# A routed expert layer in a decoder kernel: the second token half is routed at the first expert tile, and ScalarE weights the results

## Chip, cores and metric

The kernel runs on one core of a Trainium2 chip. The metric is the device time of one execution in microseconds (us); lower is better.

## What is computed

Two decoder layers over 4 x 256 tokens of width 128, each sublayer preceded by a layer norm and added to x: a scan, block attention over a context (the cross phase), a layer of 8 experts of which each token takes 2, rotary attention, attention with box features, and a chain of three products. The change touches the end of the cross phase and the expert layer:

```python
x = x + _L0_xattn_ref(_layernorm(x, axis=-1), ctx_1024, ctx_1024, ...)
x = x + _L0_ffn_ref(_layernorm(x, axis=-1), L0_ffn_gate_w, L0_ffn_w1, L0_ffn_w2)

def _L0_ffn_ref(x, gate_w, w1, w2):
    gate_probs = softmax(einsum('bnd,de->bne', x, gate_w))
    top_k_probs, top_k_idx = top_k(gate_probs, 2)
    top_k_weights = top_k_probs / sum(top_k_probs)
    comb = sum(one_hot(top_k_idx, E) * top_k_weights[..., None], axis=2)
    h = gelu(einsum('bnd,edf->benf', x, w1))
    expert_out = einsum('benf,efd->bend', h, w2)
    return einsum('bne,bend->bnd', comb, expert_out)
```

## The kernel before

**Blocks.** Each phase is a block in which every engine has its own in-order program; a block ends when all engines have ended theirs, and the next begins behind it. Engines wait for each other on semaphores only. SyncE issues plain loads and stores, GpSimd the indirect ones.

**The expert layer.** Tokens are kept in eight tiles of 128, in two halves of four tiles. A half is routed as a whole. Its normalised rows z are made (two tiles on VectorE, two on ScalarE), transposed by TensorE, and copied to zT. The logits are a small product (`route_logits_tensor`, L1396). VectorE picks the two best experts (`route_pick_vector`, L1430), TensorE counts tokens per expert (`route_counts_tensor`, L1404), VectorE turns the counts into slots (`route_slots_vector`, L1452) and, after ScalarE's exponential of the gap (`route_odds_scalar`, L1501), into shares (`route_shares_vector`, L1472), and finds out which expert owns which tile of slots (`route_owners_vector`, L1482). ScalarE copies z into rows to be sent (`route_rows_scalar`, L1493). GpSimd scatters these rows by slot to DRAM, eight indirect DMAs per half, one per choice and tile (`route_scatter_pool`, L1506). SyncE waits for all eight and loads the slots of the half back, sorted by expert, in four loads (`load_slots`, L1518). A half fills 15 tiles of 128 slots, 30 in all.

**The expert block (`moe_phase`, L1533).** For tile j TensorE makes the hidden product (`hidden(j)`, L1674, 4 chunks, 8 matmul instructions), ScalarE applies Gelu (L1641), TensorE makes the expert product (`expert(j)`, L1683), one tile behind the hidden one. Slot rows are first transposed in chunks of 1, 2, 4, 4 and 4 tiles per half (`transpose_chunk`, L1656, one PSUM bank), which ScalarE copies out (`copy_chunk`, L1627). VectorE copies the weights of the tile's expert into a ring of four (`copy_weights`, L1388) and multiplies each result by its share (L1599); GpSimd stores the result by an indirect DMA (L1581). The four loads back of the combined rows are SyncE's (L1571), and VectorE adds them to x (`add_half`, L1591). Chunk n+1 is transposed right after the hidden product of the first tile of chunk n, also from the first half into the second.

**Where the halves are routed.** Half 0 is routed inside the cross phase, in its last batch. That phase follows a list of items (`narrow_plan`, L746) that all engines walk: S and M are scores and maxima, X a score product whose exponential ScalarE takes, P the product with the values, T the transposes of a finished result, which VectorE mixes (`mix`, L1096), U the transposes of z, L the logits and C the counts of the router. `ROUTE_AT` (L743) says behind which of the last batch's eight X items U, L and C stand. Most items share a ring of three PSUM bank pairs (`Ring`, L709): an item waits until the item three places earlier has been read. GpSimd then issues its eight scatters and SyncE the four loads, still in the cross block. Half 1 is routed in the expert block: z at tile 2, logits at tile 4, counts at tile 6; its scatters stand in GpSimd's queue ahead of the eighth result store (`ROUTED_BY`, L1528).

## Time and profile before

| | before |
|---|---|
| median of 3 runs | 629.4 us (628.1 to 633.17) |
| profiled execution | 632.81 us |
| its span | 631.0 us |
| TensorE busy | 502.7 us (80%) |
| VectorE busy | 381.8 us (61%) |
| ScalarE busy | 266.3 us (42%) |
| GpSimd busy | 130.6 us (21%) |
| mean granted TensorE clock | 0.915 of full speed |

The page gives the busy time of each engine and, in 40 slices of 15.8 us, where it lies. The two lines below are TensorE's and GpSimd's (each digit is a tenth of a slice). Slices 9 and 10 hold the end of the cross phase, 11 to 16 the expert block. The first half of slice 13 is thin for TensorE:

```profile
PE   4966668887395696447689978799899999999794
POOL 2580000000526545400000025307201500000000
```

Spans of GpSimd are rough. An engine's idle time costs only where something on the path to the end waits for it. In rows of the trace, L12 is line 12 of the kernel, "<-" after an instruction's names is what it reads, and the bracket at the end is the idle time before it and what ended it.

### The profile page before, as it was taken

Reading aid. Unit: us, or ns where it says so; the run is one execution under the profiler, and the core shown is the slowest. Engines: PE = TensorE matmul, PEld = TensorE weight load, DVE = VectorE, ACT = ScalarE, POOL = GpSimd, SP = SyncE. Lnnn points to the kernel's source line nnn. Section 1 sums busy time; section 2 is a strip of 40 time slices with the busy share of each in tenths; the row PEclk is TensorE's granted clock in tenths of the full one; section 3 lists DMA queues with packets and bytes.
Section 4 is the critical chain, followed back from the end, with each engine's and each line's share of the span. In section 5 each row is a group of like instructions: output and inputs, shape, how many; then the busy total and the mean of one; then the engine's idle time right before and its main releaser. Section 6 shows DMA issues by size and latency. Waiting matters only on the chain. (4 is left out here: it accounts for less than half of the span.)

```text
span 631.0 us, 11681 instructions
## 1 busy us (share of the span) xinstructions
PE 502.7 (80%) x4654; PEld 355.9 (56%) x4658; DVE 381.8 (61%) x849; ACT 266.3 (42%) x371; POOL 130.6 (21%) x134
## 2 busy tenths in 40 slices
PE   4966668887395696447689978799899999999794
PEld 3844425544295696324345455585587668657562
DVE  6375796887565265577768547366626644662644
ACT  3554454667262132145457743363147125323112
POOL 2580000000526545400000025307201500000000
PEclk9998687999699799687789988899999999999999
DMA  9200000410321331660000011005501630360001
GB/s 288 98 0 1 2 0 3 188 80 3 98 83 39 102 100 47 218 114 1 2 1 3 1 34 34 1 2 122 78 1 68 67 33 3 93 73 1 2 1 34
DMA packets 29001, 33.39 MB, mean 53 GB/s; under 512 B 3412, under 2 KB 25588, under 8 KB 28628
## 3 DMA queue, kind: packets, MB, share of 16 engines
q1 hardware_dynamic: 27188, 28.62, 18.3%
q0 software_dynamic: 1472, 3.03, 1.4%
q10 hardware_dynamic: 288, 1.00, 0.5%
q8 instruction: 38, 0.62, 0.4%
q14 instruction: 15, 0.12, 0.1%
HBM read 24.19 MB, written 10.44 MB: 55 GB/s over the span
## 5 line engine op out<-in xcount | busy, mean ns | idle before, releaser
L2187 DVE SCALAR_TENSOR_TENSOR box_e<-ps,box_e 128x512 f32<-128x512 f32 x64 | 41.0, 685 | 44.0 <-PE ps L2057 44.0
L2136 ACT ACTIVATE box_e<-ps 128x1024 f32<-128x1024 f32 x32 | 32.8, 1024 | 60.2 <-PE ps L2041 59.7
L1047 ACT ACTIVATE cross_e<-ps 128x1024 f32<-128x1024 f32 x32 | 32.7, 1022 | 30.6 <-PE ps L971 30.5
L2172 DVE TENSOR_REDUCE box_top<-ps 128x4 f32<-128x1024 f32 x32 | 38.5, 1215 | 10.2 <-PE ps L2025 10.0
L1047 ACT ACTIVATE rotary_e<-ps 128x1024 f32<-128x1024 f32 x32 | 32.8, 1024 | 27.0 <-PE ps L971 26.5
L1142 DVE TENSOR_REDUCE rotary_top<-ps 128x4 f32<-128x1024 f32 x32 | 37.9, 1219 | 6.2 <-PE ps L953 5.6
L1142 DVE TENSOR_REDUCE cross_top<-ps 128x8 f32<-128x1024 f32 x32 | 37.7, 1220 | 5.6 <-PE ps L953 5.1
L2123 ACT ACTIVATE box_factors<-ps 128x512 f32<-128x512 f32 x16 | 9.6, 597 | 74.6 <-PE ps L2076 74.6
L2025 PE MATMUL ps<-box_k,box_q 64*128 64x256 f32 x256 | 36.6, 413 | 2.8 <-DVE box_top L2172 2.5
L2036 PE MATMUL ps<-box_q,box_k 64*128 64x256 f32 x256 | 35.8, 399 | 0.7 <-DVE box_top3T L2176 0.5
L2057 PE MATMUL ps<-box_sums,box_pairs 42*128 42x128 f32 x512 | 35.3, 278 | 0.9 <-DVE box_e L2187 0.9
L1674 PE MATMUL ps<-slot_columns,tile_weights 128*128 128x128 f32 x240 | 34.2, 290 | 0.2 <-issue 0.2
L2057 PEld LDWEIGHTS ps<-box_sums,box_pairs 42*128 42x128 f32 x512 | 31.1, 187 | 5.5 <-issue 5.4
L2025 PEld LDWEIGHTS ps<-box_k,box_q 64*128 64x128 f32 x256 | 23.4, 195 | 17.1 <-issue 7.0
L1683 PE MATMUL ps<-tile_weights,hidden 128*128 128x128 f32 x240 | 32.6, 281 | 0.0
L1641 ACT ACTIVATE hidden<-ps 128x512 f32<-128x512 f32 x30 | 17.9, 597 | 33.5 <-PE ps L1674 33.4
L1674 PEld LDWEIGHTS ps<-slot_columns,tile_weights 128*128 128x128 f32 x240 | 31.6, 206 | 0.5 <-issue 0.4
L1514 POOL DMA_INDIRECT slots<-token_rows,slot_index x8 | 8.0, 1003 | 111.7 <-DVE token_rows L1479 109.6
L2089 PE MATMUL ps<-box_e,box_v 128*64 128x256 f32 x256 | 30.6, 383 | 0.0
L1393 DVE COPY tile_weights<-expert_weights 128x1024 f32 x30 | 21.2, 709 | 15.2 <-issue 9.0
L1683 PEld LDWEIGHTS ps<-tile_weights,hidden 128*128 128x128 f32 x240 | 30.1, 197 | 0.0
L221 PE MATMUL ps<-const,z 128*128 128x128 f32 x48 | 10.7, 358 | 23.5 <-DVE z L169 22.9
(303 smaller groups left out, 1087.1 us busy)
## 6 DMA issues: line engine op xcount, KB each, us to landing
expert_weights<-in_experts SPq DMA_DIRECT2D x1, 4096.0 KB, 13.4
box_pairs<-pair_features SPq DMA_DIRECT2D x64, 64.0 KB
pair_features<-late_box_feat SPq DMA_DIRECT2D x3, 1024.0 KB, 3.9
wide<-in_wide SPq DMA_DIRECT2D x4, 512.0 KB, 5.4
slots<-in_empty_slots SPq DMA_DIRECT2D x2, 975.0 KB, 12.1
late_box_rows<-in_box_rows SPq DMA_DIRECT2D x3, 512.0 KB, 4.9
box_pairs<-size_waves SPq DMA_DIRECT2D x16, 80.0 KB
pair_features<-early_box_feat SPq DMA_DIRECT2D x1, 1024.0 KB, 5.1
```

The source lines that it names most:

```text
L1047: act.activation(n.e[:, r % 4, :, :].rearrange("p g c -> p (g c)"), k.ps[:, bank:bank + 2, :].rearrange("p a c -> p (a c)"), ACT.Exp, scal ...
L1142: ins = dve.tensor_reduce(out, k.ps[:, bank:bank + 2, :].rearrange("p r (h a c) -> p (r h) a c", h=2, a=kinds), AX_X, ALU.max)
L1393: dve.tensor_copy(m.w[j % WEIGHT_RING][:, :], m.experts[:, bass.ds(column, 2 * F)]).then_inc(m.w_copied, 1)
L1674: mm = pe.matmul(k.ps[:, HIDDEN_BANKS[n], tile(c)], m.w[j % WEIGHT_RING][:, tile(c)], slotT[:, tile(j)], start=True, stop=True)
L1683: mm = pe.matmul(k.ps[:, OUT_BANKS[j % len(OUT_BANKS)], 0:D], h[:, j % len(HIDDEN_BANKS), tile(c)], m.w[j % WEIGHT_RING][:, F + c * D:F + ...
L2025: mm = pe.matmul(k.ps[:, bank + h % 2, j // 2 * S:j // 2 * S + S], q2[r, h // 2, tile(item[2])], k2[r, h // 2, :], start=True, stop=True)
L2036: pe.matmul(k.ps[:, bank + h % 2, j // 2 * S:j // 2 * S + S], k2[r, h // 2, tile(item[2])], q2[r, h // 2, :], start=(j < 2), stop=False, s ...
L2057: mm = pe.matmul(out[:, :, j, :], pairs[at, u % 2, NG4 * item[3] + j, :], sums[at, NG4 * item[3] + j, :], start=True, stop=True)
L2089: mm = pe.matmul(k.ps[DK * side:DK * side + DK, 6 + n % 2, c % 2 * S:c % 2 * S + S], v2[:, b % 2, kb, h, :], e[:, (KB * b + kb) % 3, h, :] ...
L2136: ins_ = act.activation(e[:, (KB * b + item[2]) % 3, 4 * item[3]:4 * item[3] + 4, :].rearrange("p (c a) q -> p a c q", a=2), k.ps[:, bank: ...
L2172: ins_ = dve.tensor_reduce(top[:, t, 4 * item[3]:4 * item[3] + 4].rearrange("p (c a) -> p a c", a=2), k.ps[:, bank:bank + 2, :].rearrange( ...
L2187: ins_ = dve.scalar_tensor_tensor(out=part, in0=k.ps[:, G_BANK + 2 * (n % 2) + r, :] .rearrange("p (h q) -> p h q", h=H), scalar=1e-6, in1 ...
```

## The change

- The cross phase walks its last batch in another order: U, L and C stand behind the X items 1, 2 and 5 (they stood behind 2, 4 and 6), and the two T items of the batch before behind 5 and 6 (1 and 3). ScalarE takes the odds one X earlier.
- Six of half 0's eight scatters stay in the cross block. The other two are the first of GpSimd's instructions in the expert block, and the four loads of half 0 are SyncE's first there.
- In the expert block z and zT of half 1 are made ahead of everything else; its logits are taken at tile 0, its counts at tile 3, its scatters stand ahead of the third result store.
- The multiplication of each result by its share moves from VectorE to ScalarE, behind the Gelu of the next tile. VectorE's loop is left with the copies of weights and the router's steps; `norm_root` stands behind the loop.
- The chunks of the second half are transposed no earlier than at tile 15, with chunks 5 and 6 ahead of the expert product of tile 14.

```diff
-ROUTE_AT = {2: "U", 4: "L", 6: "C"}
+ROUTE_AT = {1: "U", 2: "L", 5: "C"}
+MIX_AT = (5, 6)
-            if b >= 1 and n in (1, 3):
+            if b >= 1 and n in (1, 3) and not (kinds == 2 and b == B - 1):
                 plan.append(("T", b - 1, n // 2))
...
+            if b == B - 1 and kinds == 2 and n in MIX_AT:
+                plan.append(("T", b - 1, MIX_AT.index(n)))
...
-            elif m and item == ("X", B - 1, NG - 1, KB - 1):
+            elif m and item == ("X", B - 1, NG - 1, 0):
                 route_odds_scalar(act, m, 0)
...
             sp.dma_start(m.experts[:, :], ins["experts"]).then_inc(m.experts_loaded, 16)
-            load_slots(sp, k, m, 0)
...
-            route_scatter_pool(pool, k, m, 0)
+            route_wait_pool(pool, m, 0)
+            route_scatter_pool(pool, k, m, 0, range(SCATTERS_EARLY))
...
-Z_AFTER, LOGITS_AFTER, COUNTS_AFTER = 2, 4, 6
-ROUTED_BY = 7
-HOME_AT = 24
-SIZES_AT = 19
+SCATTERS_EARLY = 6
+LOGITS_AFTER, COUNTS_AFTER = 0, 3
+ROUTED_BY = 2
+HOME_AT = 22
+SIZES_AT = 14
...
-            box_store_pairs(sp, k, box, 0)
-            load_slots(sp, k, m, 1)
+            for i in range(2):
+                load_slots(sp, k, m, i)
+                if i == 0:
+                    box_store_pairs(sp, k, box, 0)
...
+            route_scatter_pool(pool, k, m, 0, range(SCATTERS_EARLY, CHOICES * HT))
             box_cosine_pool(pool, box, 0)
             for j in range(SLOT_TILES):
                 if j == ROUTED_BY:
-                    route_scatter_pool(pool, k, m, 1)
+                    route_wait_pool(pool, m, 1)
+                    route_scatter_pool(pool, k, m, 1, range(CHOICES * HT))
...
-            for j in range(SLOT_TILES):
-                dve.wait_ge(m.expert_ready, j + 1)
-                dve.tensor_scalar(y[:, j, :], k.ps[:, OUT_BANKS[j % len(OUT_BANKS)], 0:D], slot_rows(j)[:, D + 1:D + 2], None,
-                                  ALU.mult).then_inc(weighted, 1)
-                if j + WEIGHT_RING < SLOT_TILES:
-                    copy_weights(dve, m, j + WEIGHT_RING)
...
+            dve.wait_ge(m.logits_then_counts, 1)
+            step(route_logits_vector(dve, k, m, ROUTE_BANK))
+            for c in range(CHOICES):
+                route_pick_vector(dve, k, m, 1, c)
+            for j in range(SLOT_TILES - WEIGHT_RING):
+                copy_weights(dve, m, j + WEIGHT_RING)
+                if j == COUNTS_AFTER - 2:
                     dve.wait_ge(m.logits_then_counts, 2)
                     step(route_counts_vector(dve, k, m, ROUTE_BANK))
                     route_slots_vector(dve, k, m, 1)
...
+            def weigh(j):
+                act.wait_ge(m.expert_ready, j + 1)
+                act.activation(y[:, j, :], k.ps[:, OUT_BANKS[j % len(OUT_BANKS)], 0:D], ACT.Copy,
+                               scale=slot_rows(j)[:, D + 1:D + 2]).then_inc(weighted, 1)
+
+            norm_z_scalar(act, k, s, 1)
+            norm_zT_scalar(act, k, s, ROUTE_BANK)
             copy_chunk(0)
             copy_chunk(1)
             for j in range(SLOT_TILES):
+                if j == HALF_TILES:
+                    copy_chunk(len(CHUNKS))
+                    copy_chunk(len(CHUNKS) + 1)
...
-                if j == chunk_tiles(c).start and 1 <= c < 2 * len(CHUNKS) - 1:
+                if j == chunk_tiles(c).start and 1 <= c % len(CHUNKS) < len(CHUNKS) - 1:
                     copy_chunk(c + 1)
...
+                if j >= 1:
+                    weigh(j - 1)
+                if j == 1:
                     route_rows_scalar(act, k, m, s, 1)
-                elif j == COUNTS_AFTER - 1:
+                elif j == COUNTS_AFTER:
                     route_odds_scalar(act, m, 1)
+            weigh(SLOT_TILES - 1)
...
+            norm_tensor(pe, k, s, 1, ROUTE_BANK)
             transpose_chunk(0)
             transpose_chunk(1)
             for j in range(SLOT_TILES + 1):
+                if j == HALF_TILES:
+                    transpose_chunk(len(CHUNKS))
+                    transpose_chunk(len(CHUNKS) + 1)
+                    expert(j - 1)
                 if j < SLOT_TILES:
                     hidden(j)
...
-                if j >= 1:
+                if j >= 1 and j != HALF_TILES:
                     expert(j - 1)
```

## Rows read from the trace of the kernel before

**Rows 1.** Windows: length, busy PE, PEld, DVE, ACT, POOL, granted clock, DMA share, GB/s
```profile
170.80:198.40 27.60, 25.69 (x208) 24.88 (x208) 19.95 (x75) 14.99 (x25) 11.30 (x10) 0.91 0.26 87
198.40:209.80 11.40, 0.00 (x0) 0.00 (x0) 0.41 (x1) 0.55 (x1) 8.65 (x10) 0.71 0.19 56
209.80:247.60 37.80, 37.68 (x319) 37.47 (x319) 23.39 (x57) 12.76 (x23) 17.72 (x18) 0.95 0.30 90
209.80:212.00 2.20, 2.17 (x10) 2.20 (x11) 0.00 (x0) 0.28 (x1) 0.50 (x1) 0.50 0.98 256
```

**Rows 2.** Waits, window 198 to 210: engine line, waited for: us, times, longest
```profile
PE ps L1664 <- DMA slot_rows_late<-slots: 11.5, 1, 11.5
```

**Rows 3.** Timeline, GpSimd: first and last scatter of half 0, first of half 1, last store
```profile
157.02 1.19 POOL L1514 DMA_INDIRECT slots<-token_rows,slot_index  x1 [109.59 <-DVE token_rows L1479]
...
166.22 0.96 POOL L1514 DMA_INDIRECT slots<-token_rows,slot_index  x1 [0.30 <-issue]
...
195.96 1.25 POOL L1514 DMA_INDIRECT slots<-token_rows_late,slot_index  x1 [0.30 <-issue]
197.51 1.42 POOL L1514 DMA_INDIRECT slots<-token_rows_late,slot_index  x1 [0.30 <-issue]
...
250.73 0.96 POOL L1581 DMA_INDIRECT expert_rows<-expert_out,slot_rows_late  x1 [0.30 <-issue]
```

**Rows 4.** Timeline, end of the cross phase, TensorE and ScalarE: start, us, instruction, idle before
```profile
142.44 0.88 ACT L176 ACTIVATE z<-x,shift,rstd 128x128 f32<-128x128 f32 x2 [0.37 <-DVE shift L163]
...
145.28 0.39 PE L968 MATMUL ps<-cross_q,cross_k 64*128 64x256 bf16 x4 [1.21 <-DVE z L1126]
...
150.56 2.01 ACT L1047 ACTIVATE cross_e<-ps 128x1024 f32<-128x1024 f32 x2
...
152.99 0.39 PE L968 MATMUL ps<-cross_q,cross_k 64*128 64x256 bf16 x4
...
153.64 1.02 ACT L1047 ACTIVATE cross_e<-ps 128x1024 f32<-128x1024 f32 x1 [0.58 <-PE ps L971]
```

**Rows 5.** Timeline, end of the cross phase, VectorE
```profile
143.03 0.25 DVE L1116 TENSOR_TENSOR cross_mix_tmp<-ps,cross_block_weights 128x16 f32<-128x16 f32 x2
...
149.76 0.19 DVE L1417 COPY logits<-ps 128x32 f32<-128x32 f32 x1
...
153.09 0.20 DVE L1421 COPY expert_counts<-ps 128x40 f32<-128x40 f32 x1 [0.38 <-PE ps L1411]
...
155.91 0.16 DVE L1479 TENSOR_TENSOR token_rows<-moe_odds,moe_share 128x4 f32<-128x4 f32 x1
...
156.60 0.17 DVE L1489 TENSOR_SCALAR weight_column<-tile_owner 128x15 int32<-128x15 f32 x1
...
165.06 0.69 DVE L1219 TENSOR_TENSOR x<-x,ps 128x512 f32<-128x512 f32 x1
```

**Rows 6.** Timeline, SyncE's loads and the start of the expert block
```profile
168.53 1.87 SPq L1522 DMA_DIRECT2D cross_full<-slots  x4
170.84 0.45 PE L1664 MATMUL ps<-const,cross_full 128*128 128x128 f32 x1 [5.89 <-PEq L1253]
...
172.57 3.54 PE L1674 MATMUL ps<-slot_columns,tile_weights 128*128 128x128 f32 x16
...
175.93 0.16 DVE L163 SCALAR_TENSOR_TENSOR shift<-mv,rstd 128x4 f32<-128x4 f32 x1
...
253.00 0.93 SPq L1571 DMA_DIRECT2D token_out<-expert_rows  x2
```

**Rows 7.** Timeline, expert stage: a 128x128 copy, eight matmuls at full clock, a table load
```profile
171.33 0.28 ACT L1631 ACTIVATE slot_columns<-ps 128x128 f32<-128x128 f32 x1 [8.51 <-PE ps L1664]
...
179.51 1.06 PE L1674 MATMUL ps<-slot_columns,tile_weights 128*128 128x128 f32 x8
...
186.12 1.28 ACT L1503 ACT_TABLE_LOAD   x1
```

**Rows 8.** Tile view, result stores of half 0: min/median/max ns, first and last start
```profile
L1581 POOL DMA_INDIRECT expert_rows<-expert_out,cross_full x15: 952/958/1476, 178.1 to 220.8; - x15
```

More of the change, by code:

```diff
@@ L1503, in route_odds_scalar, with route_wait_pool @@
     act.activation(m.odds[:, i, :], m.odds[:, i, :], ACT.Exp).then_inc(m.gap_exp, 1)
-def route_scatter_pool(pool, k, m, i):
+def route_wait_pool(pool, m, i):
     pool.wait_ge(m.rows_ready, i + 1)
@@ L1510, in route_scatter_pool @@
     pool.wait_ge(m.slots_ready, i + 1)
-    for c in range(CHOICES):
-        for t in range(HT):
-            n = c * HT + t
-            pool.indirect_dma_start(k.slots[i], bass.IndirectOffsetOnAxis(m.slot[:, i, n:n + 1].bitcast(U32), 0),
-                                    m.rows[i][:, c, t, :], None).then_inc(m.scattered[i], 16)
+def route_scatter_pool(pool, k, m, i, which):
+    for n in which:
+        pool.indirect_dma_start(k.slots[i], bass.IndirectOffsetOnAxis(m.slot[:, i, n:n + 1].bitcast(U32), 0),
+                                m.rows[i][:, n // HT, n % HT, :], None).then_inc(m.scattered[i], 16)
 def load_slots(sp, k, m, i):
@@ L1595, in add_half @@
                     step(dve.tensor_tensor(k.x[:, of, :], k.x[:, of, :], back[:, c, of, :], ALU.add))
-            for j in range(SLOT_TILES):
-                dve.wait_ge(m.expert_ready, j + 1)
-                dve.tensor_scalar(y[:, j, :], k.ps[:, OUT_BANKS[j % len(OUT_BANKS)], 0:D], slot_rows(j)[:, D + 1:D + 2], None,
-                                  ALU.mult).then_inc(weighted, 1)
-                if j + WEIGHT_RING < SLOT_TILES:
-                    copy_weights(dve, m, j + WEIGHT_RING)
-                if j == LOGITS_AFTER - 2:
-                    dve.wait_ge(m.logits_then_counts, 1)
-                    step(route_logits_vector(dve, k, m, ROUTE_BANK))
-                    route_pick_vector(dve, k, m, 1, 0)
-                elif j == LOGITS_AFTER - 1:
-                    route_pick_vector(dve, k, m, 1, 1)
-                elif j == COUNTS_AFTER - 1:
+            dve.wait_ge(m.logits_then_counts, 1)
[5 more added lines that the diff above has]
+                if j == COUNTS_AFTER - 2:
                     dve.wait_ge(m.logits_then_counts, 2)
@@ L1621, in _ @@
                     norm_stats(dve, k, norm_sems(k, "rotary"), 0)
-                elif j == HOME_AT + 2:
-                    norm_root(dve, k, norm_sems(k, "rotary"), 0)
+            norm_root(dve, k, norm_sems(k, "rotary"), 0)
             add_half(1)
@@ L1642, in _ @@
                 c = chunk_of(j)
-                if j == chunk_tiles(c).start and 1 <= c < 2 * len(CHUNKS) - 1:
+                if j == chunk_tiles(c).start and 1 <= c % len(CHUNKS) < len(CHUNKS) - 1:
                     copy_chunk(c + 1)
-                if j == Z_AFTER - 1:
-                    norm_z_scalar(act, k, s, 1)
-                elif j == Z_AFTER:
-                    norm_zT_scalar(act, k, s, ROUTE_BANK)
-                elif j == Z_AFTER + 1:
+                if j >= 1:
+                    weigh(j - 1)
+                if j == 1:
                     route_rows_scalar(act, k, m, s, 1)
-                elif j == COUNTS_AFTER - 1:
+                elif j == COUNTS_AFTER:
                     route_odds_scalar(act, m, 1)
+            weigh(SLOT_TILES - 1)
         @block.tensor
@@ L1692, in _ @@
                     c = chunk_of(j)
-                    if j == chunk_tiles(c).start and 1 <= c < 2 * len(CHUNKS) - 1:
+                    if j == chunk_tiles(c).start and 1 <= c % len(CHUNKS) < len(CHUNKS) - 1:
                         transpose_chunk(c + 1)
-                    if j == Z_AFTER:
-                        norm_tensor(pe, k, s, 1, ROUTE_BANK)
-                    elif j == LOGITS_AFTER:
+                    if j == LOGITS_AFTER:
                         route_logits_tensor(pe, k, s, 1, ROUTE_BANK).then_inc(m.logits_then_counts, 1)
```

## Prediction

> **What bounds the kernel now.** I read the busy time by stage first, since the change touches only 138 to 259 us of a span of 631. TensorE is the engine that works through the expert stage: 25.7 us busy of 27.6, then nothing at all for 11.4 us, then 37.7 of 37.8 [rows 1]. The view of the waits names that hole: TensorE's transpose of the first slot rows of the second half waits 11.5 us for their load [rows 2]. In the code that transpose stands behind the hidden product of tile 11 (the chunk loop runs over both halves), so the in-order queue holds back tiles 11 to 14, whose rows are there. The load waits for eight scatters on GpSimd, the first of which starts at 195.96 [rows 3], after seven result stores and after VectorE's routing of the second half. So a wait sets the end of this stage, and TensorE's work sets the rest. What follows the stage (rotary, box, chain) starts behind a block end and moves with it; I count every microsecond won or lost here as one of the kernel.
>
> **Part 1: the routing of half 0 moves ahead of the T items in the cross phase.** Before, in the last batch, the order is X, T(2,0), X, U, X, T(2,1), X, L, X, X, C, X, T(3,0), T(3,1); X is a score product with its exponential, T the transposes of a result that VectorE then mixes. After, it is X, X, U, X, L, X, X, X, C, T(2,0), X, T(2,1), X, T(3,0), T(3,1). All share a ring of three bank pairs, so each item waits until the item three places before it has been read. That this rule costs time is seen in the row at 145.28: X waits 1.21 us for the last operation (L1126) of VectorE's mix [rows 4]. In the new order the last X (3,3,1) stands three behind T(2,0), and VectorE takes T(2,0) only after C's whole list: counts, slots, shares, owners. I follow the chain:
> - U and L come earlier. z is ready at 143.3 (142.44 and 0.88, [rows 4]); U, the copy to zT and L take some 2.6 us more (an estimate: four transposes, one copy, eight small matmuls), so the logits are there at 145.9. The picks take at most 3.1 us (from 149.76, and the copy of the counts, with C's product between, starts at 153.09, [rows 5]): the mask is ready at about 149, before C needs it.
> - ScalarE's exponentials keep their pace: the one that starts at 150.56 [rows 4] starts at about 150.4 and ends at 151.4. X(3,3,0) now waits for it, since C and T(2,0) hold the other two places: its product starts at 151.45, its exponential runs from 152.1 to 153.1 (product start to exponential start is 0.65, as 152.99 to 153.64, [rows 4]).
> - The odds (L1503) follow that exponential: 153.3. The shares wait for them: 153.3 plus 0.65 is 153.95. Owners, until the end of the row L1489, take 0.7 (156.07 to 156.77, [rows 5]): 154.7.
> - The mix of T(2,0) takes 2.2 us (143.03 until X is let go at 145.28, [rows 4, 5]): 156.9. Only then does the last X start, where it was 152.99 [rows 4]. That is **3.9 us later**, and everything behind it is one chain: exponential, P product, copy, T(3,0), two mixes, projection, the addition to x that ends at 165.75 [rows 5]. New end of the cross phase: 169.65.
> - GpSimd gains 2.1 us: shares at 153.95 instead of 156.07, so its first scatter starts at 154.9 instead of 157.02 [rows 3]. Seven steps from 157.02 to 166.22 are 1.31 us each, so six scatters are done by 162.5, hidden by the cross phase.
>
> Bounds of this part: nothing, if the last X were not held (then the chain is as before), and 5.4 us, if TensorE's idle time in front of the last X lowers its clock to the 0.50 that the stretch behind the hole shows [rows 1]: the products and transposes behind it (some 3 us by estimate) would take twice as long, half of it hidden by VectorE's mixes. I take 3.9, from the rows it is made of.
>
> **Part 2: two scatters and the loads move behind the block end.** Before, SyncE issues the four loads inside the cross block (168.53 to 170.40), and the next block starts at 170.84 [rows 6]. After, the cross block ends with VectorE at 169.65 and the next starts 0.45 later, at 170.1. GpSimd's two last scatters start at 170.2 and 171.5, the loads are issued 2.3 us after the last one's start (166.22 to 168.53, [rows 3, 6]) at 173.8, and the first transpose could start at 176.1 at the latest (168.53 to 170.84, also 2.3). But TensorE now has the z transposes of half 1 in front. VectorE's statistics end 5.25 us after the block start (L163 starts at 175.93 and takes 0.16, block start 170.84, [rows 6]): 175.35. ScalarE's two z tiles take 0.9 [rows 4], the last transpose and its latency some 0.4: 176.6. So the norm chain and not the loads is late by then; the split costs nothing beyond it, and if the norm chain were 0.5 us shorter the scatters would be the bound. From chunk 0 to the first hidden product it takes 1.7 us as before (170.84 to 172.57, [rows 6]). **First hidden product: 178.3 instead of 172.57, 5.7 us later.**
>
> **Part 3: the expert stage without the hole.** Before, the product stream ran from 172.57 to 198.4 and from 209.8 to 247.6, together 63.6 us. It holds 30 hidden and 30 expert products, all chunk transposes, logits and counts, its own small stalls and two starts at low clock: 16 matmuls in 3.54 us at 172.57, where 8 take 1.06 later, and again behind the hole, where the first 2.2 us are granted 0.50 [rows 1, 6, 7]. After, the second slow start is gone (some 2.0 us lost in it, half of about 4 us), and at tile 15 the pair of small chunks with ScalarE's copy between leaves a gap of about 0.6. The table load for the odds (1.28 us, [rows 7], one in and one back) stays; it stalls TensorE about 1.1 us before and after. Sum 62.2: the last expert product ends at 178.3 + 62.2 = **240.5 instead of 247.6**.
>
> The Trainium skill, "ScalarE: Activation LUTs", section "What ACT_TABLE_LOAD costs", puts a drain of about 1.38 us beside each load of 1.28. By that rule the two switches would stall TensorE some 2.8 us more and the sum would be so much later; the trace shows the next activation right behind each load, so it goes without.
>
> Does the second half arrive in time? Logits come at tile 0 now, near 181; picks until 184; counts at tile 3, near 187; slots and shares until about 190.5 (3.0 us from 153.09 to 156.07, [rows 5], and the odds behind a table load). Scatters start at 190.9 instead of 195.96. Eight at 1.31 are done by 201.4, the rows stand in SBUF at about 204.5. TensorE reaches tile 15 after half of its 62 us, at 209. The wait is gone with 4.5 us to spare. Moving VectorE's multiplication of the results to ScalarE costs ScalarE 0.28 us, the size of its copy of the same 128x128 [rows 7], and not more than 0.45 with the scale read per partition; with a Gelu of 0.6 and a chunk copy of 0.6 at six tiles that is 1.6 us at most in a tile of 2.0 (37.8 us for 19 tiles, [rows 1]). It waits in ScalarE's queue for the expert product before it, which ends while TensorE makes the next hidden product, so the next Gelu is not late. VectorE's copies of weights lose their companion and stay ahead.
>
> **Part 4: the end of the stage.** Before, the last three results waited for VectorE's norm_root, and the last store started at 250.73, 3.1 us after TensorE's last product [rows 1, 3]. ScalarE now has nothing else to do: 0.28 for it and as much again for the two hand-overs gives 0.6, so the last store starts at 241.1. GpSimd must not be late itself: from 190.9 it issues 8 scatters and 28 stores; at 1.31 us the last one starts at 190.9 + 35 x 1.31 = 236.8. What follows the last store (the load at 253.00, [rows 6], the additions, the block end) is unchanged.
>
> **Sum.** 250.73 - 241.1 = 9.6 us. The profiled execution took 632.81 us for a span of 631.0; it would become 623.2. The median of the runs shown is 629.4, 3.4 lower, so I forecast **619.8 us**.
>
> **Rivals.**
> 1. *The cross phase is not longer* (0.13). For it: the mix is only one of several operations that the last X could meet; if the exponential of X(3,3,0) or the odds come earlier than I think, less is lost. Against: the ring rule and the 1.21 us already seen [rows 4]. The gain would be 9.6 + 3.9 = 13.5: 615.9.
> 2. *A smaller gain, 2 to 6 us* (0.16). The slow clock at the start. The first 16 matmuls take 3.54 us, half speed [rows 6]; after, TensorE idles longer ahead of them and does the logits there (eight matmuls, 1.8 us at that rate), and the picks (3.0 us without a break on VectorE) delay the weight copies of tiles 4 and 5. Together with the 1.5 us of part 1's upper bound this costs 4 to 6: about 625.
> 3. *The hole stays in part* (0.07). If the second half's routing is late (the counts product behind tile 3, the odds behind a Gelu), scatters that start at 195.5 put the rows at 209; from there each microsecond is lost. Starting as late as 197 would leave a gain of about 6: 623.4 and up.
> 4. *GpSimd becomes the bound and the kernel is slower* (0.08). 36 issues in a row stand between the shares and the last store. They cost 1.26 us each when VectorE is quiet, but 1.25 + 0.30 and 1.42 + 0.30 beside its copies [rows 3]. From a mean of 1.43 us they set the end ((241.1 - 190.9) / 35); from 1.71 the gain is gone ((250.7 - 190.9) / 35), and at 1.95 the last store starts at 259.2, 8.5 us later than before: 637.9. For it: VectorE copies weights without a break there. Against: most stores take 0.96 (median 0.958, longest 1.476, [rows 8]), and eight in a row averaged 1.31 with VectorE busy.
> The Trainium skill, "SBUF — State Buffer", section "SBUF: two separate sides", states the mechanism of rival 4: a copy of fp32 within SBUF on VectorE locks GpSimd out of the port by which it writes its descriptors. The trace agrees only in a few issues (1.42 against 0.96), which is why its chance is small.
>
> **Numbers.** The main case (gain 7 to 13 us) has 0.56. The range that should hold 8 in 10 goes from 614.5 (rival 1 and a little) to 626.5 (rival 2); outside lie rival 4 and the edges. A measurement of this kernel can tell about 1% (6.3 us) from no change. Faster by over 1% takes the main case but its lower edge (0.53) and rival 1: 0.66. Within 1%: that edge, rivals 2 and 3: 0.26. Slower: rival 4, 0.08.
>
> **What would show it.** Part 1: a wait of TensorE's last X for L1126 and the cross phase's last addition at about 169.6; wrong, if that ends before 167. Part 2: first hidden product near 178, with the z transposes and not the load ended last before it. Part 3: no idle stretch of TensorE over 2 us between the first hidden product and the last expert product, some 62 us apart, and scatters of half 1 starting near 191. Part 4: the last store under 1 us behind the last expert product. GpSimd idle before its last stores would rule out rival 4. The forecast is wrong above all if the cross phase loses more than the 3.9 us or TensorE's clock stays low for longer.

## The result, and the profile after

The changed kernel takes **626.7 us** (median of 20 runs, 623.05 to 632.77), the kernel before 630.65 us on the same chip (20 runs, 628.1 to 633.17). The ratio is 0.9944, with a 95% interval from 0.9925 to 0.9963: 3.5 us faster, a little over half a per cent. The forecast was 619.8 us, with a range up to 626.5.

The page of the kernel after (busy time, then slices of 15.6 us):

```profile
PE 505.0 (81%) x4654; PEld 355.7 (57%) x4658; DVE 373.5 (60%) x819; ACT 277.2 (44%) x401; POOL 132.9 (21%) x134
PE   4876577777659995546889888799899999999784
POOL 2580000001215775400000027116203400000000
```

The thin slice in the middle of the expert stage is gone: 13 to 15 are full for TensorE, and GpSimd works steadily there. VectorE has lost 8.3 us of work and ScalarE gained 10.9, the weighting of the results. TensorE's thin place is now in slices 11 and 12 (156.5 to 187.7): the end of the cross phase and the start of the expert block.

The windows of the kernel after (columns as in [rows 1]): two stretches of the cross phase, then the start of the expert stage and the rest of it:

```profile
142.50:149.00 6.50, 6.50 (x52) 3.50 (x48) 2.54 (x14) 3.69 (x6) 0.00 (x0) 0.50 0.01 3
...
156.50:164.00 7.50, 6.57 (x41) 4.32 (x42) 3.22 (x18) 5.19 (x6) 4.31 (x5) 0.50 0.15 48
178.90:187.00 8.10, 7.46 (x36) 7.06 (x36) 2.54 (x14) 3.98 (x7) 0.00 (x0) 0.51 0.61 195
187.00:244.70 57.70, 55.27 (x491) 54.39 (x489) 28.46 (x66) 33.92 (x69) 40.12 (x37) 1.00 0.27 81
```

The first three stretches, 22 us together, ran at half clock. The last row answers to the first three of [rows 1]: no hole is left, and TensorE is busy for 55.3 of 57.7 us.

TensorE in the cross phase, timeline of the kernel after (answers to [rows 4]):

```profile
140.77 0.77 PE L221 MATMUL ps<-const,z 128*128 128x128 f32 x4 [1.58 <-DVE z L169]
...
142.61 1.88 PE L1403 MATMUL ps<-weights,zT 128*128 128x8 f32 x8
...
156.51 0.60 PE L971 MATMUL ps<-cross_q,cross_k 64*128 64x256 bf16 x4 [3.25 <-DVE z L1129]
...
160.55 3.64 PE L1006 MATMUL ps<-const,cross_oT 128*128 128x128 f32 x16 [0.81 <-ACT cross_oT L1043]
```

The last X waits 3.25 us for the mix, as part 1 said. There is a second idle stretch, which part 1 hadn't priced: U now stands so early that TensorE waits 1.58 us for z. Behind it the eight matmuls of the logits take 1.88 us, and behind the long wait sixteen transposes take 3.64.

VectorE from the end of the mix of T(2,0) to the shift of half 1, same timeline:

```profile
156.16 0.29 DVE L1129 TENSOR_TENSOR z<-cross_products 128x128 f32<-128x128 f32 x1
...
170.41 0.69 DVE L1222 TENSOR_TENSOR x<-x,ps 128x512 f32<-128x512 f32 x1 [0.20 <-PE ps L1212]
...
174.09 1.25 DVE L157 TENSOR_SCALAR var<-mv 128x4 f32<-128x4 f32 x1
...
177.34 0.16 DVE L163 SCALAR_TENSOR_TENSOR shift<-mv,rstd 128x4 f32<-128x4 f32 x1
```

The chain is the one foreseen: counts, slots, shares, owners, then the mix, then the last X. The addition ends at 171.10 and shift of half 1 at 177.50. In between stands a surprise: L157, on four elements per partition, took 1.25 us; before it was 0.17.

The start of the expert block, GpSimd, SyncE and TensorE (answers to [rows 6]):

```profile
172.00 0.95 POOL L1519 DMA_INDIRECT slots<-token_rows,slot_index  x1 [9.97 <-POOLq L1256]
...
174.24 1.07 POOL L403 TENSOR_SCALAR early_box_feat<-early_box_feat 128x1024 f32<-128x1024 f32 x1
...
175.57 1.87 SPq L1527 DMA_DIRECT2D cross_full<-slots  x4
...
177.94 1.16 PE L221 MATMUL ps<-const,z 128*128 128x128 f32 x4 [7.64 <-DVE z L169]
...
180.44 1.91 PE L1686 MATMUL ps<-slot_columns,tile_weights 128*128 128x128 f32 x8
182.14 1.71 PE L1403 MATMUL ps<-weights,zT 128*128 128x8 f32 x8
```

The load is issued 3.6 us behind the block's start, and what TensorE waits for is z, not the load. But all TensorE work here runs at half speed.

The expert stage (answers to [rows 2, 3, 7]): the routing of half 1 with its two table loads, the first chunk of half 1, the one other gap, and the end:

```profile
192.33 1.28 ACT L1506 ACT_TABLE_LOAD   x1
...
193.84 1.28 ACT L1654 ACT_TABLE_LOAD   x1
195.14 0.60 ACT L1654 ACTIVATE hidden<-ps 128x512 f32<-128x512 f32 x1
...
195.27 1.29 POOL L1519 DMA_INDIRECT slots<-token_rows_late,slot_index  x1 [4.16 <-DVE token_rows_late L1482]
...
195.79 1.16 PE L1695 MATMUL ps<-tile_weights,hidden 128*128 128x128 f32 x8 [1.21 <-ACT hidden L1654]
...
207.69 1.87 SPq L1527 DMA_DIRECT2D slot_rows_late<-slots  x4
...
213.30 0.27 PE L1676 MATMUL ps<-const,slot_rows_late 128*128 128x128 f32 x1
...
239.95 1.13 PE L1686 MATMUL ps<-slot_columns,tile_weights 128*128 128x128 f32 x8 [0.71 <-issue]
...
242.65 0.96 POOL L1591 DMA_INDIRECT expert_rows<-expert_out,slot_rows_late  x1 [0.67 <-ACT expert_out L1639]
242.70 2.01 PE L1695 MATMUL ps<-tile_weights,hidden 128*128 128x128 f32 x16
...
244.44 0.95 POOL L1591 DMA_INDIRECT expert_rows<-expert_out,slot_rows_late  x1 [0.83 <-ACT expert_out L1639]
245.69 0.95 POOL L1591 DMA_INDIRECT expert_rows<-expert_out,slot_rows_late  x1 [0.30 <-issue]
```

The first load of half 1 is issued at 207.69, and in two experiments below where TensorE waits for it, it starts 2.0 us behind that issue (v5: 207.00 and 208.99; v6: 209.86 and 211.84). So the rows are there at 209.7, 3.6 us before the transpose at 213.30, which waits for nothing. The last store starts 0.98 us behind the last product. GpSimd had no slack to speak of: from 195.27 to 241.02 it issued one indirect DMA behind the other, never idle for more than 0.31 us, 32 steps of 1.43 us on average, and only behind that did it wait for ScalarE (0.67 us at 242.65, 0.83 at 244.44).

**A ledger of positions.** The profiled executions of the two kernels already differ by 2.2 us ahead of the changed code, so I count from an instant that the change doesn't move: the end of the shift (L163) of half 0's norm, 142.40 before and 140.24 after. From there, in us (the same is read for all experiments below; the times of "last store" are what the stage passes on):

| | cross phase's last addition ends | first hidden product | last expert product ends | last store starts |
|---|---|---|---|---|
| before | 23.35 | 30.17 | 105.11 | 108.33 |
| after | 30.86 | 40.20 | 104.47 | 105.45 |
| after, old cross order | 23.33 | 33.12 | 97.03 | 99.10 |
| after, TensorE kept warm in the cross phase | 26.81 | 36.15 | 100.08 | 101.06 |
| before, new cross order | 28.12 | 29.73 | 104.47 | 107.70 |
| before, new chunk order | 23.46 | 29.70 | 100.61 | 103.84 |
| after, old chunk order | 30.95 | 40.30 | 106.72 | 107.71 |
| after, old cross order, warm start of the expert block | 23.46 | 32.60 | 93.85 | 95.21 |

After minus before is 2.9 us at the last store, beside the 3.5 us of the ratio. Each row is one execution. At the cross phase's last addition the executions with the old order agree within 0.13 us (23.33 to 23.46 in this table). Those with the new one and no extra products do not: 28.12 to 30.95 in this table, 31.79 in v4 below.

### The profile page after: what moved, and what is told of

It is laid out like the page before. It is cut to its first block and busy times, and to the rows that moved or that the text cites. A ratio compares the mean times of both kernels' runs of the same rounds, so it can differ in the third digit from the quotient of the medians.

```text
span 625.8 us, 11679 instructions
## 1 busy us (share of the span) xinstructions
PE 505.0 (81%) x4654; PEld 355.7 (57%) x4658; DVE 373.5 (60%) x819; ACT 277.2 (44%) x401; POOL 132.9 (21%) x134
## 5 line engine op out<-in xcount | busy, mean ns | idle before, releaser
L221 PEld LDWEIGHTS ps<-const,z 128*128 128x128 f32 x48 | 7.9, 188 | 33.8 <-DVE z L169 27.0
## 6 DMA issues: line engine op xcount, KB each, us to landing
slots<-in_empty_slots SPq DMA_DIRECT2D x2, 975.0 KB, 12.8
```

## Experiments

The theory after this reading: the expert stage gained about what was forecast, and the cross phase lost twice as much, half of it by the order's waits and half by TensorE's clock. The rival: the loss is elsewhere, in the two-block split, in ScalarE's new work, or in the chunks. "Warm" below means products into a PSUM bank that nobody reads; they are extra work and leave nothing out.

### The cross phase: waits or clock?

**v1_old_cross**: the changed kernel with the cross phase's old order.

```diff
-ROUTE_AT = {1: "U", 2: "L", 5: "C"}
-MIX_AT = (5, 6)
+ROUTE_AT = {2: "U", 4: "L", 6: "C"}
...
```

> The changed kernel with the cross phase's last batch in the old order (U, L, C behind X 2, 4, 6, T behind 1 and 3, odds at the last X); all else as changed. In the profile after, the distance from the norm's shift (L163) to the last addition of the cross phase is 31.0 us against 23.5 before: 7.5 us more. Theory (the new order loses it): the kernel is 7 to 8 us faster than the changed one, about 619 against 630.6 before, first hidden product about 8 us earlier. Rival (the loss would be hidden, because the scatters start later by the old order and the loads of half 0 are then the bound): at most 3 us faster than the changed one, 624 or more.

Measured: 623.37 us against 630.32, ratio 0.9858 (0.9816 to 0.9901). The new order costs 0.9% of the kernel in its own surroundings, about 5.4 us; the ledger says 6.4. The interval is wide: of six runs two took 617.9 and 619.1 us and four 622.4 to 625.2. The median stayed 4 us above what I expected. The start of its expert block shows one reason, its end another:

```profile
174.37 1.16 PE L221 MATMUL ps<-const,z 128*128 128x128 f32 x4 [8.09 <-DVE z L169]
...
242.85 0.96 POOL L1588 DMA_INDIRECT expert_rows<-expert_out,slot_rows_late  x1 [0.30 <-issue]
```

z of half 1 is late by the norm chain, and after an idle stretch of 8.09 us TensorE starts at half speed, whatever the cross order. And the last store starts 2.07 us behind the last product, with no wait for ScalarE: here GpSimd is the last by about a microsecond. Its 36 issues take from 192.09 to 242.85, 1.45 us each on average, and that is just past the 1.43 from which rival 4 said that they set the end.

**v2_warm_cross**: the changed kernel, with TensorE kept busy in both of its idle stretches of the cross phase. Nothing in the order is changed.

```diff
+        if item == ("U", B - 1):
+            pe.wait_ge(s.pv_copied, NG * (B - 1))
+            keep_warm(pe, k, 7)
+        elif m and item == ("X", B - 1, NG - 1, KB - 1):
+            pe.wait_ge(s.pv_copied, NG * B - 2)
+            keep_warm(pe, k, 12)
```

> The changed kernel with small products on TensorE (7 ahead of U, 12 ahead of the last X, results never read) in its two idle stretches of the cross phase, so that its clock stays up. Theory (3.9 of the 7.5 us are the order's waits, 3.6 are the low clock behind the idle stretches): logits in 1.06 us instead of 1.88, the last T items in 1.9 instead of 3.6, cross phase 3 to 3.6 us shorter, about 623.5. Rival (the clock costs nothing, the waits cost all 7.5): the same as the changed kernel, 626.7, or slower by the products in the way.

Measured: 623.37 us, ratio 0.9892 (0.9862 to 0.9922), as expected. Windows and timeline of this run:

```profile
142.60:149.00 6.40, 6.39 (x83) 3.47 (x83) 3.42 (x17) 4.76 (x8) 0.00 (x0) 1.00 0.01 3
```

```profile
156.18 0.39 PE L977 MATMUL ps<-cross_q,cross_k 64*128 64x256 bf16 x4 [0.66 <-DVE z L1135]
...
159.36 1.94 PE L1012 MATMUL ps<-const,cross_oT 128*128 128x128 f32 x16 [0.81 <-ACT cross_oT L1049]
```

With full clock the transposes take 1.94 us instead of 3.64. This splits the 7.5 us of the cross phase. The last X starts 10.6 us behind the common instant before, 14.1 in this run (156.18 - 142.07) and 16.3 after. So the order's waits cost **3.5 us** (14.1 - 10.6), the half clock behind the wait for z **2.2 us** (16.3 - 14.1), and the half clock behind the wait for the mix **1.9 us** (from the last X to the addition 12.7 us here, 14.6 after).

**v3_cross_only**: the kernel before with nothing but the new cross order.

> The kernel before with only the cross phase's last batch in the new order. Theory: the cross phase's last addition comes 7.5 us later; but before, the block end waited for the loads until 4.65 us behind that addition, and the loads now start 2.2 us earlier, so the block ends only some 3 us later: 633.6 against 630.6. Rival (scatters decide, so an earlier routing helps): 628.4, 2.2 us faster.

Measured: 633.41 us, ratio 1.0043 (1.001 to 1.0076): slower, as expected. Its timeline:

```profile
144.16 1.06 PE L1403 MATMUL ps<-weights,zT 128*128 128x8 f32 x8
...
155.94 0.39 PE L971 MATMUL ps<-cross_q,cross_k 64*128 64x256 bf16 x4 [3.25 <-DVE z L1129]
...
159.39 3.65 PE L1006 MATMUL ps<-const,cross_oT 128*128 128x128 f32 x16 [0.79 <-ACT cross_oT L1043]
```

Here TensorE idled for the same 1.58 us in front of U and 3.25 us in front of the last X, and the logits took 1.06 us. So whether the clock falls behind the short stretch differs between executions; the logits took 1.88 us in five profiles with this stretch (after, v4, v6, v7, v10) and 1.06 in this one alone. Behind the 3.25 us the clock fell each time (after, v3, v4, v6, v7: 3.64 or 3.65 us for the transposes), and in all but the changed kernel's only behind the last X, which still took 0.39 us there (0.60 after). With full clock until then, the last X starts 14.1 us behind the common instant (155.94 - 141.82), as in v2: the price of the waits comes out the same without extra products. The profile of this run doesn't show a loss at the last store (107.70), while the ratio does; it is one of the two shortest executions, 628.37 us where the median is 633.4. Part of the longer cross phase is covered here: before, the block ended with SyncE's four loads (168.53 to 170.40, [rows 6]) and not with the addition at 165.75, and the earlier scatters bring those loads to 165.37. In the changed kernel nothing covers it. The rest of the difference between this one profile and its ratio stays open.

**v10_mix_earlier**: the changed kernel with the two T items two places earlier, so that VectorE mixes them ahead of C's list and the last X doesn't wait for it.

```diff
-MIX_AT = (5, 6)
+MIX_AT = (3, 4)
```

> The changed kernel with the two T items behind X 3 and 4, so ahead of C, and not behind X 5 and 6. Theory (the last X waits for the mix of T(2,0), which VectorE takes only behind C's list): the wait of 3.25 us for L1129 ahead of the last X is gone, C's list comes 1 to 2 us later; distance from the norm's L163 to the cross phase's last addition 31 us in the changed kernel, 25 to 27 here; kernel 3 to 5 us faster than the changed one, 622 to 624. Rival (the loss of the cross phase comes from U and L being early): no more than 1 us faster, 626.

Measured: 626.75 us, ratio 0.994 (0.9912 to 0.9968): no better than the changed kernel, a miss. The timeline shows both halves of it:

```profile
144.79 1.88 PE L1403 MATMUL ps<-weights,zT 128*128 128x8 f32 x8
...
154.69 0.39 PE L971 MATMUL ps<-cross_q,cross_k 64*128 64x256 bf16 x4 [0.84 <-DVE z L1129]
```

The wait of 3.25 us in front of the last X is gone; the X before it waits 0.84, the clock stays up behind it, and the addition ends 27.3 us behind the common instant instead of 30.9. The last store still starts only 2.1 us earlier (103.35 against 105.45), since in this profile the stream took 65.8 us against 64.3, and the medians show nothing. I expected the whole 3 us to arrive; why it doesn't stays open.

### The start of the expert block

**v4_one_block**: the changed kernel with all eight scatters and the four loads of half 0 back in the cross block.

```diff
-SCATTERS_EARLY = 6
+SCATTERS_EARLY = 8
+            load_slots(sp, k, m, 0)      # at the end of the cross block's SyncE
...
```

> The changed kernel with all eight scatters and the four loads of half 0 back in the cross block. Theory: the z transposes of half 1 and not the loads end last ahead of the first hidden product, so nothing or less than 0.6 us is won by rows that are there at once; GpSimd's cosine then starts at the block start and no longer beside the norm's first operation, which took 1.25 us instead of 0.17, so up to 1 us more: 625.5 to 626.7. Rival (the split costs what the two scatters and the loads take behind the block start): 3 us faster, 623.5.

Measured: 627.34 us, ratio 0.995 (0.9927 to 0.9974). The split over two blocks is worth nothing that can be measured, as the prediction said. The timeline has a by-product:

```profile
174.46 1.04 POOL L403 TENSOR_SCALAR early_box_feat<-early_box_feat 128x1024 f32<-128x1024 f32 x1 [6.35 <-POOLq L1256]
...
177.34 0.17 DVE L157 TENSOR_SCALAR var<-mv 128x4 f32<-128x4 f32 x1
```

With GpSimd's cosine at the very start of the block, VectorE's L157 is back at 0.17. After the change the cosine stands behind two scatters, at 174.24, and ends at 175.31; L157 began at 174.09 and ended at 175.34. It costs 1.1 us in the chain that makes z; that the kernel's time gains by its absence is shown by no run (neither here nor in v11 and v12).

**v8_old_cross_warm_moe**: v1 with 16 warm products at the start of the expert block's TensorE program, while z is made.

```diff
+            keep_warm(pe, k, 16)
             norm_tensor(pe, k, s, 1, ROUTE_BANK)
```

> The changed kernel with the old order in the cross phase and 16 products of small weight (never read) on TensorE at the start of the expert block, while it waits 7 to 8 us for z of half 1. Theory (the stream starts at half clock: z transposes 1.16, first hidden product 1.91, logits 1.71, second hidden product 2.06, chunk 1.06 where full clock takes 0.66, 1.06, 0.96, 1.06 and 0.60): 3 to 3.5 us less than without them (623.4 measured), about 620, and the stream from the first hidden to the last expert product 3 us shorter. Rival (the start is paced by ScalarE's and VectorE's steps and not by TensorE): the same, 623.4.

Measured: **618.96 us** against 630.65, ratio 0.9831 (0.9808 to 0.9853). It is 7 us faster than the changed kernel by the ratios, and none of the three variants below is better. Against v1, which lacks only the 16 products, it is 3.9 us faster in the ledger and 4.4 by the medians, but only 1.7 by the ratios, whose intervals overlap. The timeline:

```profile
166.90 5.32 PE L232 MATMUL ps<-minus,identb 128*128 128x512 bf16 x15 [1.78 <-PEq L1253]
...
175.05 1.06 PE L1683 MATMUL ps<-slot_columns,tile_weights 128*128 128x128 f32 x8
```

The hidden product takes 1.06 us instead of 1.91. From the first hidden to the last expert product it is 61.25 us, against 63.91 in v1 and 64.27 in the changed kernel. GpSimd ends last here too (its 36 issues run from 186.81 to 237.66, 1.36 us past the last product), so I expect little more from a faster TensorE alone.

**v9_warm_project**: v8 with 17 more warm products between the last transposes of the cross phase.

> As the kernel with the old cross order and small products at the start of the expert block, and besides 5, 8 and 4 small products (never read) in TensorE's idle stretches of the cross phase's projection. Theory: the projection's eight matmuls take 1.06 us instead of 2.07 and the block ends 1 us earlier: 618.0 against 619.0. Rival (VectorE's copies of weights, which stand ahead of the last addition, are done no earlier): 619.0.

Measured: 619.93 us, ratio 0.9825 (0.9773 to 0.9878), no gain; the rival was right. The timeline, TensorE and VectorE:

```profile
161.71 1.15 PE L1211 MATMUL ps<-weights,zT 128*128 128x128 f32 x8
...
161.66 2.26 DVE L1395 COPY tile_weights<-expert_weights 128x1024 f32 x3 [1.03 <-issue]
```

The projection takes 1.15 us instead of 2.07, but the addition stands behind VectorE's three weight copies, which end at 163.92 (161.66 + 2.26) either way.

**v11_late_cosine**: v9 with GpSimd's cosine behind the first result store.

```diff
-            box_cosine_pool(pool, box, 0)
             for j in range(SLOT_TILES):
+                if j == 1:
+                    box_cosine_pool(pool, box, 0)
```

> As the first kernel of this call, and GpSimd's cosine of the box features behind the first result store, not ahead of it. Theory (VectorE's first operation of the norm's root takes 1.25 us instead of 0.17 while that GpSimd operation runs): L157 takes 0.17, z of half 1 is there 1.1 us earlier and the kernel 0.5 to 1 us faster than the first kernel of this call; the loads of half 0 (first transpose possible 6.7 us behind the block start) then become the bound. Rival (no connection between the two): no difference.

Measured: 621.16 us, ratio 0.9831 (0.9796 to 0.9867). L157 took 0.17 and z came 1.07 us earlier, as expected, yet no time was gained:

```profile
165.16 3.61 PE L232 MATMUL ps<-minus,identb 128*128 128x512 bf16 x16 [2.46 <-PEq L1255]
...
170.62 1.06 PE L221 MATMUL ps<-const,z 128*128 128x128 f32 x4 [1.85 <-DVE z L169]
```

The warm products ran at full clock, so they were over sooner, and TensorE idled 1.85 us behind them. The stage then began at half speed: 65.13 us for the stream instead of 61.12.

**v12_best**: v1 with the late cosine and 22 warm products.

> The changed kernel with the old cross order, 22 small products (never read) at the start of the expert block and GpSimd's cosine behind the first result store. In the kernel with 16 such products and the late cosine TensorE idled 1.85 us between them and the z transposes, and its stream started at low clock again (65.1 us from the first hidden to the last expert product, where 61.2 were seen with a warm start). Theory (both edits add up once the clock is kept up until z is there): stream near 61.5 us, z of half 1 1.1 us earlier than with the early cosine, kernel 1 us faster than the one with 16 products (619.0): 618. Rival (the loads of half 0, not z, end last once L157 is short): z earlier, first hidden product not, 619.

Measured: 620.77 us, ratio 0.9832 (0.9794 to 0.987), a miss; no better than v8:

```profile
168.37 7.41 PE L232 MATMUL ps<-minus,identb 128*128 128x512 bf16 x21 [2.10 <-PEq L1253]
```

z was ready earlier, but the 22 products (granted clock 0.62 from 168.4 to 175.6) ran until the z transposes at 175.61 and ended last. A fixed count is too short at one clock and too long at the other.

### The hole and the tail

**v5_chunks_only**: the kernel before with nothing but the new place of the second half's chunks, at tile 15.

```diff
+                if j == HALF_TILES:
+                    transpose_chunk(len(CHUNKS))
+                    transpose_chunk(len(CHUNKS) + 1)
+                    expert(j - 1)
...
```

> The kernel before with one edit: the chunks of the second half are transposed at tile 15 and not at tiles 11 and on. Theory (the in-order queue holds back tiles 11 to 14): their 8 products, 0.89 us each, fill 7.1 of the hole's 11.5 us; hole 4 to 4.5 us, kernel 7 us faster, 623.5 against 630.6. Rival (GpSimd's queue, 8 scatters and then all stores held behind them, sets the end): the hole shrinks but the last store moves by less than 3 us, 628 or more.

Measured: 625.13 us, ratio 0.9925 (0.9896 to 0.9955). This one edit, with no new routing at all, gains 4.7 us by the ratio, where the whole change gains 3.5; the intervals overlap, so the two can't be told apart. The timeline:

```profile
208.99 0.45 PE L1667 MATMUL ps<-const,slot_rows_late 128*128 128x128 f32 x1 [5.62 <-DMA slot_rows_late<-slots]
210.09 0.66 PE L1667 MATMUL ps<-const,slot_rows_late 128*128 128x128 f32 x2 [0.66 <-DMA slot_rows_late<-slots]
```

The hole shrank from 11.5 to 6.3 us; I had expected 4 to 4.5. Seven products fill it (hidden 12 to 14, expert 10 to 13) where I had counted eight.

**v6_old_chunks**: the changed kernel with the chunks where they were.

> The changed kernel with the chunks of the second half transposed at tiles 11 and on, as before. Theory: TensorE reaches that place near 207.1 in the time of the profile after, the rows are there at 209.6: a hole of 2.5 us, less 0.5 for the gap at tile 15 that goes, so 2 us slower than the changed kernel, 628.7. Rival (the earlier routing alone removed the hole): no hole, 626.2.

Measured: 629.94 us, ratio 0.9995 (0.9978 to 1.0011): without this edit the change gains nothing. The timeline:

```profile
211.84 0.30 PE L1673 MATMUL ps<-const,slot_rows_late 128*128 128x128 f32 x1 [2.38 <-DMA slot_rows_late<-slots]
```

The earlier routing alone leaves 2.4 us of the hole; the two edits to it overlap.

**v7_dve_weigh**: the changed kernel with the results weighted by VectorE again, ahead of each weight copy; norm_root stays behind the loop.

```diff
+            for j in range(SLOT_TILES):
+                dve.wait_ge(m.expert_ready, j + 1)
+                dve.tensor_scalar(y[:, j, :], ..., ALU.mult).then_inc(weighted, 1)
...
-                if j >= 1:
-                    weigh(j - 1)
...
```

> The changed kernel with the multiplication of the results by their shares back on VectorE, at the head of each turn of its loop. Theory: ScalarE's part is worth little by itself; VectorE's picks and its slots and shares (3 and 3.5 us in one piece) now hold results and so expert products, 1 to 2 us more in the stream, and the last store stays 1 us behind the last expert product because norm_root stands behind the loop: 627.7 to 628.7. Rival (the move to ScalarE is what shortened the tail): 629 or more, with the last store 3 us behind the last product.

Measured: 627.45 us, ratio 0.995 (0.9926 to 0.9974): within the error of the changed kernel. The timeline of the end:

```profile
243.87 2.01 PE L1696 MATMUL ps<-tile_weights,hidden 128*128 128x128 f32 x16
...
246.85 0.96 POOL L1591 DMA_INDIRECT expert_rows<-expert_out,slot_rows_late  x1 [0.30 <-issue]
```

The last store starts 0.97 us behind the last product with VectorE too, so it was not the weighting on ScalarE that cut the tail. What is left is the place of norm_root. In the kernel before it stood in VectorE's queue ahead of the last three results, and its last operation ended at 247.54:

```profile
247.58 0.87 DVE L1599 TENSOR_SCALAR expert_out<-ps,slot_rows_late 128x128 f32<-128x128 f32 x3
```

No run moves norm_root alone.

## Why the prediction was wrong

The direction and three of the mechanisms were right; the size was not. In the ledger, forecast and measured change of each term:

| term | forecast | measured |
|---|---|---|
| cross phase ends | +3.9 | +7.5 |
| from there to the first hidden product | +1.8 | +2.5 |
| product stream | -12.8 | -10.7 |
| last product to last store | -2.5 | -2.2 |
| sum | -9.6 | -2.9 |

The forecast's second row is 5.7 less 3.9, its stream 62.2 less 75.0. The measured rows are differences of the ledger: 30.86 - 23.35; 9.34 - 6.82; 64.27 - 74.94; 0.98 - 3.22.

**Part 1, the step that failed: "I take 3.9".** The chain was right, place by place: the last X waits for L1129 (L1126 before) of T(2,0)'s mix, which waits for the owners. Its size in waits alone was right too, 3.5 us (v2). But I kept the clock at nothing, with 1.5 us for it as the upper bound. It cost 4.0 us (30.86 - 26.81, v2): 2.2 behind U and 1.9 behind the last X, rounded. The first of these was not in the bound at all. I had seen that U comes earlier, but not that it comes before z is there, and had asked about the clock at one idle stretch only. What [rows 1] showed behind the hole (0.50) came back, in most profiles, behind stretches of 1.6 and 3.3 us.

The Trainium skill, "TensorE: Matmul & The Clock Gate", section "HAM oscillation — how this bites in real kernels", describes a kernel that waits between bursts of matmuls: TensorE is throttled again in the wait, and the next burst starts at the low clock. The trace agrees that idle stretches bring the low clock: 0.50 granted in 142.5 to 149, full in the same stretch of v2, where products fill the idle time. The page's example has waits of some 3 to 5 us; here one of 1.58 us was enough in five of six profiles, and the measurement decides (1.06 us for the logits in v3, 1.88 after).

**Part 2** was right in what ends last: z and not the load, so that the split costs nothing (v4). The start came 40.20 - 30.17 = 10.0 us later than before and not 5.7. 3.6 of that is part 1's miss. The other 0.7 lies between the addition and the end of the shift: 6.4 us (177.50 - 171.10) instead of 5.7, with 1.1 for L157 beside GpSimd's cosine in it. From there to the hidden product it is 2.9 us, as forecast.

The Trainium skill, "SBUF — State Buffer", section "Who interferes with whom", says that a tensor_scalar of VectorE can need the port pair that it shares with GpSimd, and that the later of the two then blocks until the first is done. The trace agrees that one waits for the other's end: L157 ends 0.03 us behind the cosine (175.34 and 175.31), and it is 0.17 long in v4, v11 and v12, where the cosine is elsewhere. It does not show which was first: by the recorded starts L157 was (174.09 against 174.24), but GpSimd's spans are rough.

**Part 3**: the hole is gone, the rows of half 1 are early by 3.6 us (forecast 4.5), the scatters start 14.8 us behind the first hidden product (195.27 - 180.44; forecast 12.6), late by the slow start: with the warm one of v8 it is 11.8 (186.81 - 175.05). The term "62.2" was too small by 2.1. I had counted one slow start at half of about 4 us, that of [rows 6]. The new start holds z transposes, chunk, two hidden products, logits and another chunk at 0.51 of the clock; v8, which starts warm, has 61.25, so this start costs 3.0 us. The remaining 1.1 us is spread; one piece is the gap of 0.71 us at 239.95. The table load stalls TensorE 1.21 us, as forecast; the drain that the Trainium skill puts beside it ("ScalarE: Activation LUTs", "What ACT_TABLE_LOAD costs") doesn't show: the Gelu begins 0.02 us behind the second load.

**Part 4**: 0.98 us instead of 0.6 behind the last product; the cause given was half wrong: the hand-over to ScalarE wasn't needed for it (v7), which leaves norm_root's place.

**The rivals.** Rival 2, a smaller gain through the slow clock, is what happened, and at about 625 us it was near. I gave it 0.16 and priced it at 4 to 6 us; it took 4.0 us in the cross phase and about 1.0 of the stream's 2.1. Rival 1 fell (the cross phase is longer), as did rival 3 (no wait for the rows). Rival 4 didn't come, but it was nearer than its 0.08 says: GpSimd ran in arrears up to 242 us at 1.43 us a step, the very pace from which that rival said it would set the end, where the forecast had counted 1.31. From the first scatter of half 1 to the last store it takes 49.6 to 50.9 us in the changed kernel (50.4) and in all its variants but v6 (v2 49.6, v1 50.8, v8 50.9; v6 51.5). With the cross order undone it ended last (v1, v8). So had part 1 been right, I estimate that the tail would have come out 0.4 to 1.1 us longer (1.36 us in v8 and 2.07 in v1, against 0.98), and I expect a later change that shortens TensorE's stream alone to gain little.

## What to carry over

Whoever moves an operation that TensorE must wait for should list every idle stretch that the new order makes, short ones too, and price the work behind each at half clock as a bound of its own. Before a large reordering, try its smallest part: here the place of one group of transposes alone (v5) gained about as much as they and a new routing together, because the routing's earlier start was paid for in the cross phase. The version to keep is the changed kernel with the old cross order and a warm start of the expert block: 618.96 us, 1.7% faster than before. v9, v11 and v12 cannot be told from it, and it is the simplest of the four.

## What the hardware showed that I had not expected

- TensorE's clock was at half (0.50) behind an idle stretch of 1.58 us in five profiles (the logits 1.88 us: after, v4, v6, v7, v10) and full in another (1.06 us, v3) of the same early U. A few products that nobody reads kept it up and gained 3.3 us in the cross phase (v2 against after, by the ratios) and, in the ledger, 3.9 at the expert block's start (v8 against v1; 1.7 by the ratios, which is within their error).
- Such products are themselves 3.61 us for 16 at full clock (v11) and longer when they start cold (5.32 us for 15 in v8, at a mean of 0.64). In the profile where they end 1.85 us ahead of the real work their effect is lost (v11); where it is 0.85 it is kept (v8).
- A VectorE operation on four elements per partition lasted 1.25 us instead of 0.17 because GpSimd worked on a large tile beside it.
